# Fourteen edge groups of a graph layer gathered as raw feature rows in the prologue

## The diff under test

Fourteen groups, the first of the sorted edges, are neither fetched nor picked. While the tables are built, GpSimd gathers their 56 tiles of raw rows of `x` (48 features) into parts of `nodes` and `gath`; VectorE takes mean and variance of them in five batches, ScalarE the root, and VectorE writes the normalised rows to `early_h`, over `dst_sb`. From the second cycle on, in fourteen cycles, one such group runs through the tail of the picked groups half a cycle apart from the picked one: ScalarE and VectorE split it into halves (`early_pair`), TensorE turns it, and so on with the same `p_lhs`, `rhs_p`, `ps_p`. Four fetched groups lead before the first cycle. There are then 85 cycles, 684 fetched groups, 84 picked ones and 14 early ones. The load of `x_t` to the output tile now waits for the normalised early rows. The branch for edges outside their window recomputes its mask; it isn't taken with these inputs.

```diff
+EARLY = 14
+EARLY_A = 36
+EARLY_B = 20
+LEAD = 4
...
-    cycles = (groups + 1) // (PERIOD + 1)
+    cycles = (groups + 1 - EARLY - LEAD) // (PERIOD + 1)
     items = cycles - 1
-    fetched = cycles * PERIOD
+    fetched = LEAD + cycles * PERIOD
...
+        early_a = nodes[:, early_at:early_at + EARLY_A * feat].rearrange("p (t f) -> p t f", f=feat)
+        early_b = gath[:, 2:4, :, :].rearrange("p s t h -> p (s t h)")[:, 0:EARLY_B * feat].rearrange(
+            "p (t f) -> p t f", f=feat)
+        early_h = dst_sb[:, 0:early_tiles * feat].bitcast(F32).rearrange("p (t f) -> p t f", f=feat)
...
+            pool.wait_ge(early_in, 16)
+            for q, (rows, first, count) in enumerate(early_parts):
+                for t in range(count):
+                    pool.indirect_dma_start(rows[:, t, :], None, x_rows, bass.IndirectOffsetOnAxis(
+                        ap=src_sb[:, first + t:first + t + 1], axis=0)).then_inc(early_rows[q], 16)
+
             for k in range(len(stores)):
                 pool.wait_ge(b_stored[k][0], 16 * ((chunks + 1) // 2))
...
+            for k in range(LEAD):
+                if k == 2:
+                    pool.wait_ge(early_ready, 1)
+                gather_group(k, 0)
             with pool.Fori(0, cycles) as it:
-                for k in range(PERIOD):
+                for k in range(LEAD, LEAD + PERIOD):
                     gather_group(k, it)
...
+            act.dma_start(src_sb[:, 0:early_tiles], src_t[:, 0:early_tiles]).then_inc(early_in, 16)
             root(0)
...
+            def keep_early_hi(c, it):
                 if c:
-                    act.wait_ge(p_folded, n)
+                    act.wait_ge(p_turned, place_e(c - 1, it) + 1)
+                    act.wait_ge(early_lo, c + it)
+                else:
+                    act.wait_ge(early_ready, 2)
+                nc.scalar.copy(early_pair[:, :, 0, :], early_h[:, ds(it * TILES + c * TILES, TILES), :]).then_inc(early_hi, 1)
...
+                    if j == 0 and 0 < c <= EARLY:
+                        keep_tail_h(place_e(c - 1, it))
+                    if j == 2 and 0 < c <= EARLY:
+                        rectify_tail(place_e(c - 1, it), c == 1)
                     if j == 4 and not first:
-                        keep_p_h(c - 1, it)
+                        keep_tail_h(place_p(c - 1, it))
+                    if j == 5 and c < EARLY:
+                        keep_early_hi(c, it)
                     if j == 6 and not first:
-                        rectify_p(c - 1, it)
-
+                        rectify_tail(place_p(c - 1, it))
+
+            act.wait_ge(early_var, len(early_parts))
+            nc.scalar.activation(early_stat[:, 3, :], early_stat[:, 2, :], ACT.Sqrt).then_inc(early_std, 1)
+            weigh_b2(0, 0)
+            rectify(0, 0)
+            act.wait_ge(early_ready, 2)
+            for k in range(pieces):
+                load_x(k)
...
+            def early_stats(q):
+                xc, first, count = early_parts[q]
+                part = slice(first, first + count)
+                sq = sq_sb[:, 0:count, :]
+                dve.wait_ge(early_rows[q], 16 * count)
+                nc.vector.tensor_reduce(early_stat[:, 0, part], xc, AX.X, ALU.add).then_inc(early_step, 1)
+                dve.wait_ge(early_step, 4 * q + 1)
+                nc.vector.scalar_tensor_tensor(
+                    xc, early_stat[:, 0, part].unsqueeze(2).to_broadcast([P, count, feat]), -1.0 / feat, xc,
+                    ALU.mult, ALU.add).then_inc(early_step, 1)
+                dve.wait_ge(early_step, 4 * q + 2)
+                nc.vector.tensor_tensor(sq, xc, xc, ALU.mult).then_inc(early_step, 1)
+                dve.wait_ge(early_step, 4 * q + 3)
+                nc.vector.tensor_reduce(early_stat[:, 1, part], sq, AX.X, ALU.add).then_inc(early_step, 1)
...
-            asides = {2: find_bases, 3: float_dst, 4: split_keys}
+            asides = {2: find_bases, 3: float_dst, 4: split_keys, 5: lambda: early_stats(0)}
...
             find_rel()
+            early_stats(1)
+            early_stats(2)
+            early_stats(3)
             dve.wait_ge(rel_ready, 1)
...
+            early_stats(4)
...
+            for rows, first, count in ((early_b, EARLY_A, EARLY_B), (early_a, 0, EARLY_A)):
+                part = slice(first, first + count)
+                nc.vector.scalar_tensor_tensor(early_h[:, part, :], rows, 0.0,
+                                               early_stat[:, 4, part].unsqueeze(2).to_broadcast([P, count, feat]),
+                                               ALU.max, ALU.mult).then_inc(early_ready, 1)
...
+            def turn_e(c, it):
+                pe.wait_ge(early_lo, c + it + 1)
+                for t in range(TILES):
+                    for s in range(2):
+                        mm = nc.tensor.matmul(ps_p[0:feat, t * P:(t + 1) * P], early_pair[:, t, s, :], ident_r[:],
+                                              start=(s == 0), stop=(s == 1))
+                mm.then_inc(p_turned, 1)
...
             def cycle(c, it, first=False, final=False):
+                ends_e = 0 < c <= EARLY
                 for j in range(PERIOD):
-                    k = c * PERIOD + j
-                    if k >= 3:
-                        make_sums(k - 3, it)
+                    k = LEAD + c * PERIOD + j
+                    make_sums(k - 3, it)
+                    if j == 3 and ends_e:
+                        make_sums_tail(place_e(c - 1, it))
                     if j == 3 and not first:
                         turn_p(c - 1, it)
-                    if k >= 1:
-                        make_z(k - 1, it)
+                    make_z(k - 1, it)
+                    if j == 1 and ends_e:
+                        make_z_tail(place_e(c - 1, it))
                     if j == 5 and not first:
-                        make_z_p(c - 1, it)
+                        make_z_tail(place_p(c - 1, it))
                     if j == 7 and not first:
-                        make_sums_p(c - 1, it)
+                        make_sums_tail(place_p(c - 1, it))
+                    if j == 7 and c < EARLY:
+                        turn_e(c, it)
                     if not final:
                         run_p(j, c, it)
...
+                    if j == 4 and ends_e:
+                        fold_tail(place_e(c - 1, it))
```

More of the change, by code:

```diff
@@ L61, in gnn @@
     assert chunks * chunk_tiles == node_tiles and chunk_tiles == 2 * units
-    assert groups * e_cols == edge_cols and cycles * (PERIOD + 1) == groups + 1 and cycles > 4
+    assert groups * e_cols == edge_cols and EARLY + LEAD + cycles * (PERIOD + 1) == groups + 1 and cycles > EARLY + 5
     assert BLOCKS * PARTS >= node_tiles and RUN_COLS * split <= BANK and runs == PERIOD
-    assert PERIOD == 2 * SLOTS
+    assert PERIOD == 2 * SLOTS and LEAD == SLOTS and early_tiles == EARLY_A + EARLY_B
     assert rounds * gen_cols * gen_k == n_nodes and piece * pieces == n_nodes and front_piece * pieces == front
@@ L138, in gnn @@
         base_bc = nodes[:, bc_at:bc_at + groups]
+        early_at = bc_at + groups
+        early_a = nodes[:, early_at:early_at + EARLY_A * feat].rearrange("p (t f) -> p t f", f=feat)
+        early_b = gath[:, 2:4, :, :].rearrange("p s t h -> p (s t h)")[:, 0:EARLY_B * feat].rearrange(
+            "p (t f) -> p t f", f=feat)
+        early_h = dst_sb[:, 0:early_tiles * feat].bitcast(F32).rearrange("p (t f) -> p t f", f=feat)
+        early_stat = key_sb[:, 0:2, :].rearrange("p a c -> p (a c)")[:, 0:5 * early_tiles].rearrange(
+            "p (a t) -> p a t", a=5)
+        early_parts = [(early_a[:, t:t + 12, :], t, 12) for t in range(0, EARLY_A, 12)] + [
+            (early_b[:, t:t + 10, :], EARLY_A + t, 10) for t in range(0, EARLY_B, 10)]
         p_dst_bc = nodes[e_row:e_row + WIN, 0:e_cols]
@@ L220, in gnn @@
         p_folded, p_out_added = sem("p_folded"), sem("p_out_added")
+        early_in, early_step, early_var = sem("early_in"), sem("early_step"), sem("early_var")
+        early_rows = [sem(f"early_rows{q}") for q in range(5)]
+        early_std, early_rstd, early_ready = sem("early_std"), sem("early_rstd"), sem("early_ready")
+        early_hi, early_lo = sem("early_hi"), sem("early_lo")
         waited = sem("waited")
@@ L228, in group_of @@
         def group_of(k, it):
-            return k // PERIOD * (PERIOD + 1) + k % PERIOD + it * (PERIOD + 1)
+            if k < LEAD:
+                return EARLY + k
+            k -= LEAD
+            return EARLY + LEAD + k // PERIOD * (PERIOD + 1) + k % PERIOD + it * (PERIOD + 1)
         def fills(k, it):
@@ L234, in p_group, with place_p, place_e @@
         def p_group(c, it):
-            return PERIOD + (c + it) * (PERIOD + 1)
+            return EARLY + LEAD + PERIOD + (c + it) * (PERIOD + 1)
+        def place_p(c, it):
+            return 2 * c + 1 + 2 * it if c < EARLY else c + EARLY + it
+        def place_e(c, it):
+            return 2 * c + 2 * it
         block = ctx.enter_context(nc.Block())
```

(142 more changed lines are left out.)

79 lines of the change are left out of this document (47 added, 32 removed).

## What the kernel has to compute

```
h   = max(layernorm(x), 0)
z   = [h[dst], h[src], edge_attr] @ W1 + b1        # 400000 x 128
msg = max(z, 0) @ W2 + b2                          # 400000 x 48
out = x + segment_sum(msg, dst)
```

## The kernel as it stood

| what | value |
|---|---|
| median of three runs | 3612.23 us |
| profiled execution, its own time | 3607.57 us |
| profiled execution, span | 3605.7 us |
| PE busy | 3405.7 us (94%) |
| POOL busy | 2663.1 us (74%) |
| DVE busy | 2592.8 us (72%) |
| ACT busy | 1755.9 us (49%) |
| POOL idle before its first gather | 4.8 us to 83.97 us |
| last stretch of the chain on a gather's DMA | from 3592.80 us, 4.33 us long |
| one DVE operation on 14 node tiles in the prologue (128 x 672) | 0.86 us |

### Its profile

How to read it: one execution, slowest core, us unless ns; L and a number is a source line. 1 busy time by engine, 2 the same in 40 slices (tenths; PEclk the granted TensorE clock), 3 DMA queues, 4 the chain that set the end, 5 groups by cost and what they waited for, 6 DMA issues and landing times.

```text
span 3605.7 us, 90357 instructions
## 1 busy us (share of the span) xinstructions
PE 3405.7 (94%) x22112; PEld 2959.7 (82%) x22112; DVE 2592.8 (72%) x6238; ACT 1755.9 (49%) x5902; POOL 2663.1 (74%) x2800
## 2 busy tenths in 40 slices
PE   7999999999999999999999999999999999999998
PEld 7888888888888887888888888888888888888887
DVE  7777777777777777777777777777777777777774
ACT  5445444444444444454444444444444445444443
POOL 0777777777777777777777777777777777777776
PEclk9999999999999999999999999999999999999997
DMA  8533333333333333333333333333333333333334
GB/s 266 126 105 100 100 100 100 103 100 98 102 104 100 99 100 104 98 101 98 101 102 100 100 100 104 100 98 101 103 99 98 101 102 102 99 101 102 101 100 101
DMA packets 269152, 380.44 MB, mean 106 GB/s; under 512 B 86180, under 2 KB 149461, under 8 KB 268006
## 3 DMA queue, kind: packets, MB, share of 16 engines
q0 software_dynamic: 89088, 182.63, 20.3%
q1 hardware_dynamic: 179718, 195.11, 18.1%
q10 hardware_dynamic: 320, 2.40, 0.4%
HBM read 362.77 MB, written 17.03 MB: 105 GB/s over the span
## 4 chain that ended last, share of the span: by engine, by line
PE 46%; POOL 24%; issue 16%; DMA 9%; ACT 3%; DVE 2%; POOLq 0%; ACTq 0%; DVEq 0%
POOL gath L420 24%; PE ps L986 21%; PE ps L970 10%; PE ps L962 9%; DMA gath<-b_table,idx 9%; PE ps L1010 2%; DVE gath L734 2%; PE ps L976 1%; ACT gath L519 1%; PE ps L936 1%; PE ps L977 1%; ACT work L529 1%; PE ps L996 0%; PE ps L1016 0%; ACT idx L503 0%
## 5 line engine op out<-in xcount | busy, mean ns | idle before, releaser
L420 POOL DMA_INDIRECT gath<-b_table,idx x2784 | 2659.0, 955 | 929.9 <-issue 887.7
L986 PE MATMUL ps<-h_tab,p_hot 128*128 128x480 f32 x6880 | 1725.4, 398 | 2.4 <-DVE p_hot L760 2.4
L986 PEld LDWEIGHTS ps<-h_tab,p_hot 128*128 128x128 f32 x6880 | 1280.4, 194 | 185.1 <-issue 2.4
L529 ACT ACTIVATE work<-ps,work 128x96 f32<-128x96 f32 x3440 | 867.9, 343 | 442.5 <-PE ps L986 428.7
L519 ACT ACTIVATE gath<-gath 128x512 f32<-128x512 f32 x696 | 439.4, 631 | 1266.7 <-DVE gath L734 1259.5
L970 PEld LDWEIGHTS ps<-onehot,gath 128*128 128x128 f32 x5568 | 693.3, 193 | 312.3 <-ACT gath L519 279.1
L734 DVE TENSOR_TENSOR gath<-ps,gath 128x512 f32<-128x512 f32 x696 | 481.4, 692 | 651.0 <-DMA gath<-b_table,idx 645.4
L970 PE MATMUL ps<-onehot,gath 128*128 128x48 f32 x5568 | 754.5, 279 | 173.9 <-ACT gath L519 169.8
L962 PE MATMUL ps<-rhs,lhs 96*128 96x128 f32 x5568 | 803.0, 289 | 3.3 <-DVE lhs L726 3.3
L962 PEld LDWEIGHTS ps<-rhs,lhs 96*128 96x128 f32 x5568 | 696.9, 196 | 3.8 <-DVE lhs L726 3.7
L726 DVE TENSOR_SCALAR_CACHE_REDUCE lhs<-nodes 48x512 f32<-48x512 f32 x696 | 517.8, 744 | 37.0 <-DMA rhs<-a_table 6.3
(11 more groups left out here) (88 smaller groups left out, 1410.2 us busy)
## 6 DMA issues: line engine op xcount, KB each, us to landing
nodes<-dst_row SPq DMA_DIRECT2D x782, 96.0 KB
lhs<-in_edge_t SPq DMA_DIRECT2D x696, 64.0 KB
gath<-b_table,idx POOLq DMA_INDIRECT x2784
work<-key_row SPq DMA_DIRECT2D x86, 256.0 KB
rhs<-a_table SPq DMA_DIRECT2D x696, 24.0 KB
work<-in_edge_t SPq DMA_DIRECT2D x172, 32.0 KB
b_table<-nodes SPq DMA_DIRECT2D x7, 512.0 KB, 3.4
a_table<-nodes SPq DMA_DIRECT2D x7, 512.0 KB, 4.9
```

The source lines that it names most:

```text
L420: pool.indirect_dma_start(gath[:, u, t, :], None, b_table, bass.IndirectOffsetOnAxis(ap=idx[:, u, t:t + 1], axis=0)).then_inc(gathered[u], 16)
L529: m = nc.scalar.activation(p_sel[:, t % 2, RUN_COLS * q + j, :], ps_run[:, r % 2, j * split:(j + 1) * split], ACT.Copy, scale=p_mask[:, RU ...
L986: mm = nc.tensor.matmul(ps_run[:, r % 2, :].rearrange("p (j w) -> p j w", j=RUN_COLS), p_hot[:, t % 2, i, :], h_parts[:, first:first + BLO ...
```

## Measured

New time over old: 0.9819, so faster.

The kernel after took 3545.65 us, the median of four runs (3543.45 to 3549.58), against 3612.3 us before: a ratio of 0.9819, with an interval of 0.9802 to 0.9836, or 66.6 us less. The profiled spans are 3605.7 and 3543.5 us.

The account below looks back on a forecast made before the run. GpSimd's gather issue was taken to set the pace, with TensorE binding the fourteen two-tail cycles: 3612 - 60 (fewer groups) + 20 (second tails) + 5 (hand-over waits) + 4 (prologue) = 3581 us, between 3558 and 3604 us.

Parts of the forecast that it names:

- The main cause of the gain: Loops: GpSimd's gather issue sets the pace, so twelve fetched groups fewer at 5.01 us each remove 60 us.
- The step that failed: Fourteen cycles with a second tail: TensorE needs 41.5 us against GpSimd's 40.1, costing at least 20 us.
- 38.2 us for a plain cycle: TensorE in the steady stretch: 382.3 us busy in ten cycles, taken as its need per cycle.
- 3.25 us for a tail: TensorE's second tail: turn, z, sums and fold, 32.5 us in ten cycles, taken as added per cycle.
- the 5 us added for new hand-over waits: Fourteen cycles with a second tail: some 5 us on top of the 20 us for new hand-over waits.
- 4 us forecast: Prologue: first z products wait for VectorE's added sums and squares, GpSimd's first two groups don't; 4 us.
- the 56 early gathers fit into GpSimd's idle time with 70 us: Prologue: 56 issues at 1.252 us take 70 us, fitting while GpSimd stood idle from 5 to 84 us.

## Afterwards

### Why the prediction was wrong

**The main cause of the gain was named, and holds.** GpSimd's issue of indirect gathers sets the pace, and 48 gathers fewer in the loops gave 60 us. In the trace of before, the gathers run from 83.97 to 3592.80 us, 1.2608 us each, and the last 48, which the kernel after doesn't have, took 60.1 us. Shown by two runs: with three gathers a group instead of four (its fourth tile not fetched) the kernel took 3321.0 us instead of 3545.7 us, and with five early groups instead of fourteen, which leaves 32 gathers more in the loops, 3576.8 us.

**The step that failed: the claim that TensorE, with a second tail, would need 41.5 us a cycle and so give back 20 us.** Both terms of it were mis-sized. The first, 38.2 us for a plain cycle, was TensorE's busy time over ten cycles in which it often waited; when nothing else holds it, it needs 37.07 us. The second, 3.25 us for a tail, added the listed busy times of its groups; in the stream the tail adds 39.63 - 37.07 = 2.56 us. Together 39.63 us, which is below the 39.94 us that GpSimd needs for 32 gathers, so the loss of 20 us never came: the fourteen cycles took 40.27 us each by GpSimd's gathers, against 40.35 us for the same cycles before. With the early tail's matmuls made twice the cycles grew to 41.89 us and the kernel took 3568.2 us instead of 3545.7 us, so the limit is there, but not yet reached.

The pace could have been read before the change: at its start the kernel before catches up, and two starts of picking runs one cycle apart stand at 143.30 and 180.36 us, 37.06 us.

The Trainium skill, page "Perfetto Trace Analysis", section "Identifying the Most-Contended Engine", says that matmul busy time "is not a good measure of how close you are to roofline", because pipelined instructions look smaller in the trace. The traces agree that it is no good measure, but not with the reason: in the kernel after, six groups of TensorE in a stretch of 400 us list 418.6 us, so here they look larger than what they cost.

**Of the 5 us added for new hand-over waits little came.** The fourteen cycles took 40.27 us, the plain ones after them 40.17 us, 1.4 us in all. TensorE's waits from 160 to 560 us, as the kernel before and then the kernel after has them:

```profile
PE ps L970 <- ACT gath L519: 17.7, 32, 1.4
```

```profile
PE ps L1103 <- issue: 0.3, 1, 0.3
```

Before, TensorE waited 32 times for rectified rows of fetched groups; the added work took the place of these waits.

**The prologue: 10 us, against 4 us forecast, and for another reason.** The forecast put 4 us on VectorE's statistics and said that the 56 early gathers fit into GpSimd's idle time with 70 us. They took 85.6 us, so the first gather of the table started 6.7 us later, and after 28 gathers the kernel was 10.2 us behind (131.85 against 121.67 us): one of these gathers took 2.65 us, and two waits for indices took 3.33 and 1.85 us instead of 1.83 and 1.38 us. With the early gathers replaced by memsets the first gather of the table started 5.4 us earlier, the last one 3.1 us and the span was 3.2 us shorter; by the kernel's time, 3543.9 us, that isn't resolved.

Full DMA engines do not explain the long early gathers: from 85 to 88 us they were 0.24 busy, and the gather made then took 3.15 us. It started under a long VectorE operation and ended 0.82 us after it (87.82 and 87.00 us):

```profile
83.58 3.42 DVE L778 SCALAR_TENSOR_TENSOR dst_sb<-dst_rel,dst_sb 128x3128 f32<-128x3128 f32 x1
84.67 3.15 POOL L447 DMA_INDIRECT gath<-in_x_rows,src_sb  x1 [0.30 <-issue]
```

24 of the 56 took 1.0 us or more, and 21 of these 24 end 0.82 us (within 0.03 us) after a VectorE operation does.

**A term that was missing: 12 us.** From the 29th gather to the 2736th the kernel after took 3399.1 us and the kernel before 3411.1 us. It is the same effect in the loops: the time that these gathers took above 0.943 us each, about the length of an undisturbed one, adds up to 28.2 us before and 16.4 us after. In the trace of before:

```profile
410.75 0.65 DVE L782 TENSOR_TENSOR work<-work 128x480 f32<-128x480 f32 x1
410.81 1.41 POOL L420 DMA_INDIRECT gath<-b_table,idx  x1 [0.30 <-issue]
412.52 0.95 POOL L420 DMA_INDIRECT gath<-b_table,idx  x1 [0.30 <-issue]
```

The first line is a step of the sum over a picked tile's rows; it ends at 411.40 us and the gather at 412.22 us. In the kernel before, 129 of the 130 gathers of 1.0 us or more end 0.82 us (within 0.03 us) after such a step, and of about 1,500 gathers that began under another VectorE operation of the loops none took 1.0 us. The difference lies mostly at one place, the third of the 32 gathers of a loop: 1.10 us on average before and 0.97 us after, 11 us over 85 cycles. So the two engines' work met less often after. The kernels without early gathers and with five early groups have the faster plain cycle too (40.19 and 40.16 us, after 40.17, before 40.31), so it goes neither with the early gathers nor with their number. Why the two meet less often isn't known, and no run moved the VectorE steps: that they hold the gathers is read from the coincidence in time.

**The sum by the two profiled spans:** -60.1 us (the last 48 gathers of before) + 10.2 us (until the 29th gather) - 12.0 us (from there to the 2736th) - 0.3 us (end, after the last gather) = -62.2 us, the whole difference. The medians differ by 4.4 us more, which is within their spread of 5 to 6 us.

### What to carry to other kernels

When two engines run within a few per cent of each other, don't price added work by busy times: find a stretch in which the second engine waits for nothing and take the distance between starts one cycle apart, for the plain cycle and for the work to be added. Read the pace of an engine that issues gathers from the count per stretch: GpSimd was only 76% busy and was the limit. Work moved into its idle time pays in full as long as the other engine stays under that pace; here the margin was 0.3 us in 40, and the added matmuls made twice cost 22.5 us. When GpSimd's gathers set the pace, also look at which VectorE operations the long ones coincide with: here they added 28 us before and 16 us after.

### What the hardware showed that was not expected

- A matmul of the tail, listed at 0.22 to 0.28 us, added 0.094 us to a dense stream (24 of them, 2.26 us a cycle).
- TensorE's granted clock was 1.00 in the stretches in which it hardly waited (the early tails of the kernel after, and 1000 to 1402 us with three gathers) and 0.94 to 0.99 in the plain stretches where it waited for gathers. There the clock fell from 2.4 to 1.2 GHz for moments: a matmul of 480 columns that mostly took 0.38 us took up to 0.75 us from 1000 to 1402 us in the kernel after, and at most 0.47 us there with three gathers a group. Filling the waits took nothing from the clock but gave it back; with three gathers the mean over the run was 0.991 instead of 0.975.
- An indirect gather of 128 rows occupied GpSimd for 0.94 us and a gap of 0.30 us whether the rows had 192 or 512 bytes. It took up to 3.80 us when it began under a VectorE operation on tensors in SBUF, the memory on the chip, and ended 0.82 us after it. VectorE's additions with one input in PSUM, where TensorE's results land, and its operations with a single input did nothing of the kind in the loops.
